# Later starts for the first row sends of a routing stage

**Trace summary.** The page is one execution under the profiler, slowest core; times in us unless marked ns, Lnnn a source line. Parts: engine busy times, 40 slices in busy tenths (PEclk is TensorE's granted clock), DMA queues, the critical chain, the costliest instruction groups (busy, mean ns, idle before and its releaser), DMA issues. The chain is left out here.

```text
span 1028.8 us, 28168 instructions
## 1 busy us (share of the span) xinstructions
PE 844.9 (82%) x9348; PEld 712.1 (69%) x9348; DVE 669.3 (65%) x2254; ACT 586.8 (57%) x1339; POOL 517.8 (50%) x619
## 2 busy tenths in 40 slices
PE   0699999999999613999998178888859989689996
PEld 0477877877877503999998155555548879579996
DVE  3788999899899533444443389999954466335554
ACT  1598888888888202666665177777746632123332
POOL 4011155655663663444442777777200636637776
PEclk9999999999999655999999599999989999889999
DMA  5000011111117132443443233333131214254441
GB/s 202 11 18 18 18 38 43 46 41 44 48 46 233 42 127 70 134 132 133 132 133 107 69 82 83 80 80 80 41 104 47 101 65 178 94 157 140 139 131 33
DMA packets 65774, 90.52 MB, mean 88 GB/s; under 512 B 21996, under 2 KB 45936, under 8 KB 65168
## 3 DMA queue, kind: packets, MB, share of 16 engines
q1 hardware_dynamic: 46576, 48.44, 15.7%
q0 software_dynamic: 17664, 40.41, 12.0%
q10 hardware_dynamic: 1440, 0.43, 0.2%
HBM read 52.64 MB, written 37.63 MB: 88 GB/s over the span
## 5 line engine op out<-in xcount | busy, mean ns | idle before, releaser
L1130 POOL DMA_INDIRECT f_rows_in<-f_xn_all,f_pos_i x128 | 126.0, 984 | 68.7 <-DVE a_mx L384 34.5
L744 POOL DMA_INDIRECT a_got<-f_rows_out,f_pos_i x128 | 123.1, 961 | 41.7 <-issue 36.0
L1496 POOL DMA_INDIRECT out<-f1e_y,f1e_ids x80 | 83.5, 1044 | 47.5 <-DVE f1e_y L1548 27.0
L1130 POOL DMA_INDIRECT f_rows_in<-f1r_xn_all,f_pos_i x64 | 61.8, 966 | 68.6 <-DVEq L1191 31.5
L1499 POOL DMA_DIRECT2D f_rows_out<-f0e_y x80 | 43.6, 545 | 100.9 <-DVE f0e_y L1551 92.8
L1551 DVE TENSOR_TENSOR f0e_y<-f0e_ps_y,f0e_w 128x256 f32<-128x256 f32 x80 | 34.0, 425 | 89.8 <-PE f0e_ps_y L1633 89.8
L1594 ACT ACTIVATE f0e_hT<-f0e_ps_h,f0e_w 128x256 f32<-128x256 f32 x160 | 67.2, 471 | 40.9 <-PE f0e_ps_h L1623 40.9
L1633 PEld LDWEIGHTS f0e_ps_y<-f0e_w,f0e_hT 128*128 128x128 f32 x640 | 84.5, 193 | 4.4 <-ACT f0e_hT L1594 0.2
L606 PE MATMUL a_ps_o<-vx,a_prT 128*64 128x18 f32 x2048 | 83.7, 216 | 1.7 <-DVE x_sb L414 1.7
L1633 PE MATMUL f0e_ps_y<-f0e_w,f0e_hT 128*128 128x128 f32 x640 | 84.9, 276 | 0.0
L606 PEld LDWEIGHTS a_ps_o<-vx,a_prT 128*64 128x64 f32 x2048 | 79.7, 140 | 7.4 <-issue 4.7
(11 more groups left out here) (253 smaller groups left out, 2058.6 us busy)
## 6 DMA issues: line engine op xcount, KB each, us to landing
f1e_x<-f_rows_in SPq DMA_DIRECT2D x40, 272.0 KB, 2.8
f0e_x<-f_rows_in SPq DMA_DIRECT2D x80, 128.0 KB, 2.0
f_rows_out<-f0e_y POOLq DMA_DIRECT2D x80, 128.0 KB, 2.0
a_ctxT<-in_ctxT SPq DMA_DIRECT2D x64, 128.0 KB, 2.0
f_w<-in_f_w SPq DMA_DIRECT2D x16, 257.0 KB
x_sb<-in_x SPq DMA_DIRECT2D x4, 1024.0 KB, 5.4
f_w<-in_f_w SPq DMA_DIRECT2D x8, 384.0 KB, 6.5
f_rows_in<-f1r_blank SPq DMA_DIRECT2D x9, 272.0 KB
```

Of the source, the lines that this page charges most:

```text
L744: pool.indirect_dma_start(got[:, n, k, :], None, N.rows_out, bass.IndirectOffsetOnAxis(ap=N.pos_i[:, k, t:t + 1], axis=0)).then_inc(arrive ...
L1130: pool.indirect_dma_start(N.rows_in, bass.IndirectOffsetOnAxis(ap=N.pos_i[:, k, t:t + 1], axis=0), self.xn_all[:, t, :], None).then_inc(se ...
L1496: pool.indirect_dma_start(rows_of_out, bass.IndirectOffsetOnAxis(ap=ids[:, n, u:u + 1], axis=0), y[:, n, u, :], None, bounds_check=B * S - ...
```

**Timings so far.**

| | us |
|---|---|
| median of three runs | 1031.21 |
| lowest, highest | 1028.53, 1031.71 |
| the profiled execution's own time | 1030.51 |
| its span in the trace | 1028.8 |
| PE, DVE, ACT, POOL busy over the whole span | 844.9, 669.3, 586.8, 517.8 |
| POOL busy with the 64 sends (line 1130, `f1r_xn_all`) | 61.8, 966 ns each |
| POOL idle just before these sends | 68.6 |

**Reference program.**

```python
x = x + xattn0(layernorm(x), ctx)      # attention, 16 heads
x = x + ffn0(layernorm(x))             # 16 experts, each token goes to 2
x = x + xattn1(layernorm(x), ctx)      # attention, 2 heads
# last layer, on 8192 tokens of 128 values:
xn = layernorm(x)
idx = argmax(xn @ router.T)            # one of 8 experts per token
y  = (silu(xn @ gate[idx].T) * (xn @ up[idx].T)) @ down[idx].T
ys = silu(xn @ w_gate_s.T) * (xn @ w_up_s.T) @ w_down_s.T    # shared expert
x  = x + y + ys
```

**Change tried.** Before each pair of tiles is sent, GpSimd waits for one more value of `kept`, the result count. For pairs 0 to 4 it is G + 5, for 5 to 9 G + 4, for 10 to 14 G + 3, for 15 to 19 G + 2, and from pair 20 on G + 1, which is what `send` waits for anyway. What is sent, and its order, stay the same.

```diff
             pool.memset(blank[:, :, 2 * C:2 * C + 1], float(B * S)).then_inc(blank_ready, 1)
+            BEHIND, STEPS_PER_PAIR = 4, 5
             for t in range(0, TILES, 2):
+                G = t // 2
+                pool.wait_ge(K.kept, min(GROUPS, G + 1 + max(0, BEHIND - G // STEPS_PER_PAIR)))
                 K.send(pool, t // CHUNK, t, t + 2)
             pool.wait_ge(K.sent, 16 * TILES * N.top)
```

**Effect.** Run time stayed within half a per cent, up by 0.38%.

The kernel after the change takes 1034.13 us (median of 23 runs, 1030.21 to 1036.61) against 1030.36 us before (23 runs): 3.8 us more, a ratio of 1.0038 with a 95% interval of 1.0026 to 1.005. The change made the kernel slower, by about 0.4%.

A forecast was written before the change was run, and what follows sets the result against it. GpSimd's queue of sends was taken to bound the stage's end: pair 14 at about 853.9 us plus 17 x 2.565 us gives 897.5 us, 4.4 us later. Forecast 1035.2 us, a little under that; likely 1032.0 to 1038.0 us.

The forecast's parts named there:

- That GpSimd and not the matrix or vector work sets the end: End of routing stage: GpSimd's sends run back to back from pair 17 to 31, 35.91 us for 14 pairs.
- almost 4 us to spare: End of routing stage: VectorE finished by 891.53 us, the last send at 895.32 us; GpSimd has no slack.
- That the early holds are free: Most early pairs of the routing stage: sending later costs nothing, since GpSimd had idle time behind them.
- The size: End of routing stage: pair 31 sent at 897.5 us against 893.09 us, so the stage ends 4.4 us later.
- the lag from a result to the send that it releases: Pair 14 after result 17: 1.19 us from result start to send, so it leaves at about 853.9 us.
- the pace of the unbroken row: Sends behind pair 14: 17 pairs back to back at 2.565 us a pair.
- its own sum: Whole kernel: the full 4.4 us more; the forecast of 1035.2 us was put a little under it.
- The way to the other side: TensorE, 796 to 816 us: regains at most 1.7 us, later steps some 3 us shorter; about 1030.5 us; faster 0.07.

**Why the prediction was right.**

**Main cause.** GpSimd sends the 32 pairs of tiles (0 to 31) in order, each when VectorE has written the result that it waits for. The stage ends with GpSimd's queue of sends, and the change moved the start of the unbroken part of that queue. Pair 14 now waits for result 17 of VectorE instead of result 15. That holds it back by 10.26 us. Behind pair 14 GpSimd had 6.65 us of idle time in the kernel before; that much of the hold is taken up. From pair 14 to pair 31 the sends now go one behind another with only 0.30 us between them, so the rest of the delay, 3.6 us, reaches the end of the stage: counted from the stage's start, pair 31 leaves at 133.67 us instead of 130.00, and the next stage's first load starts at 140.52 us instead of 136.84. These 3.7 us are the measured loss, 1034.13 against 1030.36 us. Holding back pair 14 alone, and no other pair, gave 1033.98 us; holding it back alone until result 20 gave 1041.5 us (the kernel before took 1030.10 us beside these two).

**That GpSimd and not the matrix or vector work sets the end: right for the kernel after, read too generously for the kernel before.** The prediction gave TensorE and VectorE almost 4 us to spare before, because the last result was written 3.8 us before the last send ended, and took the row of sends from pair 17 on as unbroken. But in the trace before pairs 29 and 30 left 1.21 us behind the start of results 30 and 31, after 0.07 and 0.10 us of idle time, and 1.21 us is the lag with which a result released a waiting send there. At results 30 and 31 VectorE had nothing to spare; result 32 had about 0.8 us, since pair 31 left 1.99 us behind its start. By this reading a slower step would have moved the end too, which no run tried. This did the forecast no harm, because the results kept their pace: from first to last they ran in 111.11 us before and 111.10 us after. After the change the last of them was written 7.4 us before GpSimd finished (894.00 against 901.43 us), and there the queue alone sets the end.

**That the early holds are free: right.** With only pairs 0 to 9 held back, by up to 14 us, the kernel took 1030.35 us against 1030.10 beside it, an interval of 0.9992 to 1.0021. GpSimd had caught up by pair 17, where it waited for VectorE as before, and pair 31 went at 129.98 us after the stage's start against 130.00. Behind pair 9 the kernel before has 15.7 us of idle time, more than the hold.

**The size: too large by 0.7 us.** Forecast were 4.4 us, and the trace shows 3.67. Two terms of the sum were off. The first is the lag from a result to the send that it releases, taken as 1.19 us from the send of pair 17 in the trace before; where the added wait held back pair 14 it was 855.84 - 855.14 = 0.70 us. The second is the pace of the unbroken row, taken as 2.565 us a pair, the two short waits for VectorE included, and measured as (899.21 - 855.84) / 17 = 2.551 us. That is 0.49 + 17 x 0.014 = 0.73 us, the difference. The forecast time of 1035.2 us is the median of the first three runs before, 1031.21 us, plus 4.0 us, and lies 1.1 us above the measured 1034.13: 0.85 us of it because 23 runs before had a lower median, 1030.36 us, and 0.2 us by the size of the loss. That the forecast went a little under its own sum had no reason given; that it came nearer so is luck.

**The way to the other side** was that TensorE runs freer when the sends are thinned out. It did not: with 8 sends instead of 16 in the same 20 us of the stage TensorE was busy for 18.33 us against 18.29, and the step times stayed the same. That the added waits as such cost something was not so either: with all 32 waits in place, but none later than the sends need, the kernel took 1030.33 us.

The Trainium skill, "DMA: Bandwidth & Descriptors", section "Anatomy of one DMA — SWDGE (gpsimd) path", says that a DMA engine does not wait on semaphores: the wait is on the issuing engine, ahead of dispatch. The traces agree: with pair 14 alone held back, its one wait left GpSimd idle for 11.50 us and with it every send behind, also that of pair 15, whose result had been written 4.3 us before pair 14 left.

**What to carry to other kernels.**

Before a wait is added to an in-order queue that ends a stage, add up the idle time that the queue has behind that place: a hold is taken up as far as that sum goes, and what exceeds it goes into the end of the stage. In a timeline the idle time is what the brackets show over the bare distance of two instructions. Here it was 6.65 us behind pair 14, held by 10.26 us, and 15.7 us behind pair 9, held by 13.7 us: the first hold cost 3.7 us, the second nothing that could be measured. Small brackets count too: waits of 0.07 and 0.10 us showed that the row of sends was still paced by VectorE near its end. A small mean share of busy time says little: GpSimd was busy for only half of the span, and after the change the last 17 pairs of this stage waited for nothing but its queue.

**What the runs showed of the hardware that was not expected.**

The lag from the start of a result on VectorE to the start of the send that it released had two sizes. In the kernel before it was 1.19 to 1.21 us (results 9 to 18, and 30 and 31). Where an added wait asked for a later result than the send itself, it was 0.69 to 0.72 us (for one, 855.14 to 855.84 us in the trace after; 859.90 to 860.60 us where pair 14 was held until result 20). Where the added wait asked for the same result as the send, it was 1.22 to 1.24 us. What makes the half microsecond was not tried.
